# Attention heads: transposes of the probabilities and of the normalised outputs moved from TensorE to DMA, as f16 halves

## The chip, the cores and the metric

One core of one Trainium2 chip runs the whole program. The metric is the device time of one execution in microseconds (us), the median of the runs; lower is better.

## The reference

The input x is 8 batches of 256 rows and 256 columns. Its layer norm feeds two branches; their product is added to x. The attention branch is differential attention with 8 heads of two 128-wide query/key pairs and a 256-wide value, with a causal mask; the other branch is a top-2 mixture of 8 experts. Cut to what matters here:

```python
xn = layernorm(x)
qkv = xn @ Wqkv.T + b                       # q: 8 heads x 2 x 128, k: 4 x 2 x 128, v: 4 x 256 (each k, v for 2 heads)
p1 = softmax(mask(q[..., 0] @ k[..., 0].T * scale))
p2 = softmax(mask(q[..., 1] @ k[..., 1].T * scale))
p = p1 - lam * p2                           # 256 x 256 per head, causal
o = p @ v                                   # 256 x 256 per head
o = o * rsqrt(mean(o * o) + eps) * subln_w * (1 - lambda_init)
s = concat_heads(o) @ out_w.T + out_b
g = silu(moe_top2(xn))
out = x + s * g
```

## The kernel before

**Precision.** Every large product is made of f16 halves: a number is kept as a high half (its f16 rounding) and a low half (the f16 rounding of what is left), and `three` (L659 to L663) issues three matmuls for each product: high by high, low by high, high by low.

**Stages.** The span has an opening stage (layer norm, routing, the first weights), the head steps (about 50 to 560 us), the expert tiles (about 560 to 830 us) and the closing sum. The change lies in the head steps.

**Head steps.** There are 64 heads in all (8 batches by 8 heads, `n = b * NH + j`). Each engine runs its own fixed list of work for step (b, j), written out by hand; semaphores tie the engines together. Batch 0 is written out, batches 1 to 6 are a loop, batch 7 is written out with two more steps that empty the pipeline. In step n the engines do:

- TensorE: `score` of head n (L741) into banks 2 and 3 of PSUM; `transpose_p` of head n-1 (L761), three fp32 transposes of `pc` into bank 4 (`bPT`); one `proj` (L696), 12 matmuls of the projection for heads to come; `transpose_o` of head n-2 (L789), four fp32 transposes of `on` into bank 6 (`bOT`); the second `proj`; `weigh_values` of head n-1 (L774), 9 matmuls into bank 5 (`bPV`); `project_out` of head n-2 (L804), 12 matmuls into bank 7 (`bOUT`).
- ScalarE: `normalise` of head n-2 (L1051, reads `bPV`, writes `on`), `p_hi` of head n-1 (L1026, copies the transposed probabilities out of PSUM as f16), `project_hi`, `o_hi` of head n-2, `exponentials` of head n, `squares` of head n-1 (L1036, reads `bPV`), `project_hi`.
- VectorE: `out_coef` of n-2 (L1402), `maxima` of n (L1323), `p_lo` of n-1 (L1355), `negate` of n, `o_lo` of n-2 (L1346), `project_lo`, `combine` of n (L1364, writes `pc`), `mean_square` of n-1, `project_lo` (in odd steps the second is `v32`, L1215).
- GpSimd: `root` of n-1 (L596), `split` (L565, three operations on expert weights), in odd steps `value_lo` (L554).
- SyncE only issues DMAs. In the head steps its list is a loop of its own, `batch(b)`: it waits until the projections of the batch before are done, then loads `xT` (the 256 KB of transposed rows that the next projections read) and two pieces of expert weights, and stores the finished rows `so`.

`xT` has one buffer. The first projection that reads a new one is `proj(b, 6, 0)`, which waits for it:

```python
                if g == 0 and j == NH - 2 and i == 0:
                    eng.wait_ge(s_xT_in, b * 16 + 16)
```

`bPV` has one buffer too: `weigh_values` waits for `s_onorm`, that is until `normalise` has read the head before.

## Time and profile before

| what | value |
|---|---|
| runs of the kernel before | 861.57, 861.63, 863.67 us; median 861.63 us |
| the profiled execution, its own time | 863.13 us |
| its span in the trace | 861.4 us |
| busy share of the span: TensorE, its weight loads, VectorE, ScalarE, GpSimd | 86%, 69%, 70%, 54%, 42% |
| granted TensorE clock, mean over the span | 0.958 of full speed |
| instructions | 20,044 |
| DMA | 59.46 MB, 69 GB/s in the mean |

The profile shows one execution. Times within it are from the start of the span. A busy share is a mean over stages with different limits, so it is the head steps' own rows that count for this change.

### The profile page before, as it was taken

The numbers are of one execution on the slowest core, as the hardware profiler recorded it, in microseconds if no ns is written. First come the engines' busy times: TensorE is split into PE (matmuls) and PEld (weight loads), VectorE is DVE, ScalarE is ACT, GpSimd is POOL, SyncE is SP. The second block draws the span as 40 slices with busy tenths as digits, with TensorE's granted clock in tenths as the row PEclk, the third lists the DMA queues.
The fourth block names the chain that finished last, engine by engine and source line by source line (L and its number), as shares of the span: only waits on it lengthen the run. The fifth ranks groups of instructions, "written<-read, shape, count | busy, mean of one in ns | idle before, by whom it ended". The sixth has DMA issues, their size and how long they took to land. (4 is left out here: it accounts for less than half of the span.)

```text
span 861.4 us, 20044 instructions
## 1 busy us (share of the span) xinstructions
PE 736.9 (86%) x6338; PEld 591.1 (69%) x6339; DVE 600.7 (70%) x1381; ACT 467.8 (54%) x1376; POOL 365.0 (42%) x420
## 2 busy tenths in 40 slices
PE   0637898999999999999999998579999999999930
PEld 0525687888888888888888887446666667666620
DVE  6897778888888888888888888565344444434426
ACT  2824676777787777777777777452222222222211
POOL 3765776444444545444444577711111111111115
PEclk9987999999999999999999999879999999999985
DMA  9511231101110100111011111542111111111165
GB/s 316 209 35 44 75 126 58 36 13 46 46 33 12 46 33 16 42 46 34 12 46 46 35 48 34 209 165 93 41 44 39 37 43 43 37 38 46 33 216 193
DMA packets 25447, 59.46 MB, mean 69 GB/s; under 512 B 3585, under 2 KB 12929, under 8 KB 25153
## 3 DMA queue, kind: packets, MB, share of 16 engines
q1 hardware_dynamic: 20656, 47.63, 16.2%
q0 software_dynamic: 3744, 10.27, 3.3%
q10 hardware_dynamic: 1008, 1.07, 0.5%
q8 instruction: 22, 0.36, 0.2%
q14 instruction: 17, 0.13, 0.1%
HBM read 42.66 MB, written 16.29 MB: 68 GB/s over the span
## 5 line engine op out<-in xcount | busy, mean ns | idle before, releaser
L661 PE MATMUL PS<-W,WK 128*128 128x256 f16 (+1 forms) x618 | 169.9, 275 | 2.7 <-DVE WK L1471 2.1
L662 PE MATMUL PS<-W,WK 128*128 128x256 f16 (+1 forms) x618 | 169.7, 275 | 0.0
L663 PE MATMUL PS<-W,WK 128*128 128x256 f16 (+1 forms) x618 | 169.6, 274 | 0.0
L645 POOL DMA_INDIRECT y_dram<-WK x39 | 37.5, 961 | 229.8 <-DVE WK L1492 225.8
L661 PE MATMUL PS<-WK 128*128 128x256 f16 (+1 forms) x448 | 116.8, 261 | 16.9 <-ACT WK L1011 13.2
L603 POOL TENSOR_TENSOR rm<-ms,half_c 128x2 f32<-128x2 f32 x64 | 45.4, 709 | 191.5 <-DVE ms L1398 191.3
L663 PE MATMUL PS<-WK 128*128 128x256 f16 (+1 forms) x448 | 117.0, 261 | 0.0
L662 PE MATMUL PS<-WK 128*128 128x256 f16 (+1 forms) x448 | 116.9, 261 | 0.0
L1011 ACT ACTIVATE WK<-PS,ngm 128x128 f32<-128x128 f32 (+1 forms) x256 | 105.3, 442 | 20.2 <-DVE ngm L1343 20.2
L661 PE MATMUL PS<-WK,W 128*128 128x256 f16 x384 | 107.3, 280 | 3.7 <-issue 2.7
L662 PE MATMUL PS<-WK,W 128*128 128x256 f16 x384 | 107.5, 280 | 0.0
L663 PE MATMUL PS<-WK,W 128*128 128x256 f16 x384 | 107.5, 280 | 0.0
L1099 ACT ACTIVATE WK<-PS 128x768 f16<-128x768 f32 x39 | 31.6, 810 | 130.8 <-PE PS L877 130.8
L1471 DVE TENSOR_TENSOR WK<-PS,WK 128x768 f16<-128x768 f32 x39 | 37.3, 957 | 90.1 <-ACT WK L1099 90.1
L1060 ACT ACTIVATE WK<-PS,rc 128x256 f32<-128x256 f32 x128 | 53.6, 470 | 71.0 <-DVE rc L1411 71.0
L661 PE MATMUL PS<-GU,WK 128*128 x234 | 85.6, 366 | 6.9 <-issue 3.8
L1223 DVE SCALAR_TENSOR_TENSOR WK<-PS,qkb,WK 128x256 f16<-128x256 f32 x192 | 83.2, 474 | 3.7 <-ACT WK L997 2.8
L663 PE MATMUL PS<-GU,WK 128*128 x234 | 85.5, 366 | 0.0
L662 PE MATMUL PS<-GU,WK 128*128 x234 | 85.4, 365 | 0.0
L997 ACT ACTIVATE WK<-PS,qkb 128x256 f16<-128x256 f32 x192 | 81.8, 491 | 6.4 <-PE PS L663 6.4
L801 PE MATMUL PS<-ident,WK 128*128 128x128 f32 x256 | 42.6, 290 | 33.8 <-ACT WK L1060 33.4
L661 PEld LDWEIGHTS PS<-W,WK 128*128 128x128 f16 x618 | 61.1, 99 | 11.0 <-issue 3.7
(191 smaller groups left out, 1854.3 us busy)
## 6 DMA issues: line engine op xcount, KB each, us to landing
stage<-in_wgu SPq DMA_DIRECT2D x16, 704.0 KB, 4.0
WK<-xrow_dram SPq DMA_DIRECT2D x39, 129.0 KB, 2.1
GU<-in_wqkv SPq DMA_DIRECT2D x4, 1024.0 KB, 14.1
GU<-y_dram SPq DMA_DIRECT2D x8, 512.0 KB, 7.0
stage<-in_wd SPq DMA_DIRECT2D x4, 768.0 KB, 4.6
W<-in_wd SPq DMA_DIRECT2D x4, 768.0 KB, 6.7
GU<-in_x SPq DMA_DIRECT2D x4, 512.0 KB, 8.7
s_dram<-WK SPq DMA_DIRECT2D x8, 256.0 KB, 2.2
```

What stands on the lines that cost most here:

```text
L603: eng.tensor_tensor(rm[:, par, :], ms[:, par, :], half_c[:, 0:2], ALU.pow).then_inc(s_rms, 1)
L645: eng.indirect_dma_start(y_dram, bass.IndirectOffsetOnAxis(ap=xg[:, q, 256:257].bitcast(U32), axis=0), yy[:, q, :], None).then_inc(s_y_out ...
L661: nc.tensor.matmul(o, ah, bh, start=first, stop=False, **kw)
L662: nc.tensor.matmul(o, al_, bh, start=False, stop=False, **kw)
L663: return nc.tensor.matmul(o, ah, bl, start=False, stop=last, **kw)
L801: l = nc.tensor.transpose(bOT[:, (q * 2 + eb) * P:(q * 2 + eb + 1) * P], on[:, par, q, eb * P:eb * P + P], ident32[:, :])
L997: l = act(dst, bPJ[i][:, m * S:m * S + S], ACT.Identity, bias=qkb64[:, col:col + 1])
L1011: l = act(ee[:, par, m, c], bS[:, m, c], ACT.Exp, bias=ngm[:, par, q, m:m + 1], scale=SCALE, accum_out=rs[:, par, m, q:q + 1])
L1060: l = act(on[:, par, q, :], bPV[:, q * VD:q * VD + VD], ACT.Copy, scale=rc[:, par, q:q + 1])
L1099: act(hh[:, last, :], GUP[:, last, 0:768], ACT.Copy).then_inc(s_hhi, 1)
L1223: last = v.scalar_tensor_tensor(out=dst, in0=bPJ[i][:, m * S:m * S + S], scalar=qkb64[:, col:col + 1], in1=hi_, op0=ALU.add, op1=ALU.subtract)
L1471: v.tensor_tensor(hl[:, last, :], GUP[:, last, 0:768], hh[:, last, :], ALU.subtract).then_inc(s_hlo, 1)
```

## The change

Nothing of what is computed changes but where the transposes are made and in which precision they pass. `combine` writes `pc` (now one buffer) as before. ScalarE then makes the high half `ph` and VectorE the low half `pl` of it, still as rows, in the same step (`p_hi` after `squares`, `p_lo` after `mean_square`), and SyncE issues a transposing DMA for each, 128 by 384 f16, into `pth` and `ptl`. `ph` and `pl` have one buffer each. `normalise` writes the high half `onh` of the outputs straight from `bPV`, and `o_lo` now reads `bPV` as well and writes the low half `onl`, in two operations of 256 columns; two more transposing DMAs, 128 by 512 f16, make `oth` and `otl`. `project_out` runs one step later (a lag of 3 heads), so the last batch has three steps beyond its eight. Banks 4 and 6 are not used in the head steps. The DMAs that SyncE issued from `batch(b)` are now put behind the transposes in its steps (`beside`): `xT` for the next batch after `transpose_p` of j = 5, the weight pieces at j = 4 and 7, the store at j = 4. `s_load_turn` and `s_transpose_turn` are only counted, nothing waits for them.

```diff
-        pc = view(2 * 384).rearrange("p (b n) -> p b n", b=2)
-        pth = view(384, F16).rearrange("p (b n) -> p b n", b=2)
-        ptl = view(384, F16).rearrange("p (b n) -> p b n", b=2)
-        on = view(1024).rearrange("p (b q n) -> p b q n", b=2, q=2)
-        oth = view(512, F16).rearrange("p (b n) -> p b n", b=2)
-        otl = view(512, F16).rearrange("p (b n) -> p b n", b=2)
+        pc = view(384)
+        ph = view(192, F16)
+        pl = view(192, F16)
+        pth = view(384, F16).rearrange("p (b c t) -> p b c t", b=2, c=3)
+        ptl = view(384, F16).rearrange("p (b c t) -> p b c t", b=2, c=3)
+        onh = view(512, F16).rearrange("p (b q n) -> p b q n", b=2, q=2)
+        onl = view(512, F16).rearrange("p (b q n) -> p b q n", b=2, q=2)
+        oth = view(512, F16).rearrange("p (b c t) -> p b c t", b=2, c=4)
+        otl = view(512, F16).rearrange("p (b c t) -> p b c t", b=2, c=4)
...
-            for j in range(NH + 2):
+            for j in range(NH + 3):
                 step(B - 1, j)
...
+            def transpose_o(b, j):
+
+                n, par = b * NH + j, j % 2
+                if not has(n, 2):
+                    return
+                if pos(n - 3):
+                    eng.wait_ge(s_heads_out, n - 3)
+                    eng.sem_inc(s_load_turn, 1)
+                eng.wait_ge(s_onorm, n - 1)
+                eng.sem_inc(s_transpose_turn, 1)
+                eng.dma_start_transpose(oth[:, par, :, :], onh[:, par, :, :].rearrange("p q n -> p (q n)")).then_inc(s_oT_in[par], 16)
+                eng.wait_ge(s_olo, n - 1)
+                eng.sem_inc(s_transpose_turn, 1)
+                eng.dma_start_transpose(otl[:, par, :, :], onl[:, par, :, :].rearrange("p q n -> p (q n)")).then_inc(s_oT_in[par], 16)
+
+            def transpose_p(b, j):
+
+                n, par = b * NH + j, j % 2
+                if not has(n, 0):
+                    return
+                if pos(n - 1):
+                    eng.wait_ge(s_pv, n - 1)
+                    eng.sem_inc(s_load_turn, 1)
+                eng.wait_ge(s_phi, n + 1)
+                eng.sem_inc(s_transpose_turn, 1)
+                eng.dma_start_transpose(pth[:, par, :, :], ph).then_inc(s_pT_in[par], 16)
+                eng.wait_ge(s_plo, n + 1)
+                eng.sem_inc(s_transpose_turn, 1)
+                eng.dma_start_transpose(ptl[:, par, :, :], pl).then_inc(s_pT_in[par], 16)
...
+            def beside(b, j):
+
+                first, last = isinstance(b, int) and b == 0, isinstance(b, int) and b == B - 1
+                if j == 4 and not first:
+                    store_s(b - 1)
+                if not last:
+                    if j == 4 and not first:
+                        load_gu(b + 1, 0, b * 8 - 4)
+                    if j == 5:
+                        eng.wait_ge(s_proj, b * 16 + 16)
+                        eng.sem_inc(s_load_turn, 1)
+                        load_xT(b + 1)
+                    if j == 7 and not first:
+                        load_gu(b + 1, 1, b * 8)
+                    return
+                if j == 3:
+                    load_gu(0, 0, 8 * (B - 2) + 4)
+                if j == 5:
+                    load_gu(0, 1, 8 * (B - 2) + 8)
+                if j == 7:
+                    eng.wait_ge(s_gu_split, 8 * NE - 4)
+                    load_wd(0)
+                    eng.wait_ge(s_proj, 2 * NN)
+                    load_wd(1)
+                    load_wd(2)
+                    load_wd(3)
+
+            def step(b, j):
+                transpose_o(b, j)
+                transpose_p(b, j)
+                beside(b, j)
...
             load_gu(1, 0, 0)
+            load_gu(1, 1, 0)
             eng.wait_ge(s_xT_out, 16 * (B - 1))
...
-            def batch(b):
-                eng.wait_ge(s_proj, b * 16)
-                load_xT(b)
-                load_gu(b, 1, b * 8 - 8)
-                store_s(b - 1)
-                if not isinstance(b, int) or b + 1 < B:
-                    load_gu(b + 1, 0, b * 8 - 4)
...
-            batch(B - 1)
...
+            steps(eng, step)
...
-            def transpose_p(b, j):
-
-                n, par = b * NH + j, (j + 1) % 2
-                if not has(n, 1):
-                    return
-                eng.wait_ge(s_pcomb, n)
-                if pos(n - 1):
-                    eng.wait_ge(s_pThi, n - 1)
-                    eng.wait_ge(s_pTlo, n - 1)
-                for q in range(3):
-                    l = nc.tensor.transpose(bPT[:, q * P:q * P + P], pc[:, par, q * P:q * P + P], ident32[:, :])
-                l.then_inc(s_pT, 1)
-
             def weigh_values(b, j):
 
                 n, par, up = b * NH + j, (j + 1) % 2, (j - 1) // 2 % 2
                 if not has(n, 1):
                     return
-                eng.wait_ge(s_pThi, n)
-                eng.wait_ge(s_pTlo, n)
+                eng.wait_ge(s_pT_in[par], 32 * pairs(b, j, 1))
                 eng.wait_ge(s_vlo_ready, b * NG + (j - 1) // 2 + 1)
                 if pos(n - 1):
                     eng.wait_ge(s_onorm, n - 1)
+                    eng.wait_ge(s_olo, n - 1)
                 v = [(vh[:, up, t, :], vl[:, up, t, :]) for t in range(2)]
-                three(bPV[:, 0:VD], pth[:, par, 0:P], ptl[:, par, 0:P], *v[0], True, True)
-                three(bPV[:, VD:2 * VD], pth[:, par, P:2 * P], ptl[:, par, P:2 * P], *v[0], True, False)
-                l = three(bPV[:, VD:2 * VD], pth[:, par, 2 * P:3 * P], ptl[:, par, 2 * P:3 * P], *v[1], False, True)
+                three(bPV[:, 0:VD], pth[:, par, 0, :], ptl[:, par, 0, :], *v[0], True, True)
+                three(bPV[:, VD:2 * VD], pth[:, par, 1, :], ptl[:, par, 1, :], *v[0], True, False)
+                l = three(bPV[:, VD:2 * VD], pth[:, par, 2, :], ptl[:, par, 2, :], *v[1], False, True)
                 l.then_inc(s_pv, 1)
...
             def project_out(b, j):
 
-                n, par, hd = b * NH + j, j % 2, (j + NH - 2) % NH
-                if not has(n, 2):
-                    return
-                eng.wait_ge(s_oThi, n - 1)
-                eng.wait_ge(s_oTlo, n - 1)
-                if isinstance(n, int) and n == 2:
+                n, par, hd = b * NH + j, (j + 1) % 2, (j + NH - 3) % NH
+                if not has(n, 3):
+                    return
+                eng.wait_ge(s_oT_in[par], 32 * pairs(b, j, 3))
+                if isinstance(n, int) and n == 3:
...
             def step(b, j):
                 score(b, j)
-                transpose_p(b, j)
                 proj(b, j, 0)
-                transpose_o(b, j)
                 proj(b, j, 1)
                 weigh_values(b, j)
...
-            def p_hi(b, j):
-
-                n, par = b * NH + j, (j + 1) % 2
-                if not has(n, 1):
-                    return
-                eng.wait_ge(s_pT, n)
-                if pos(n - 2):
-                    eng.wait_ge(s_pv, n - 2)
-                act(pth[:, par, :], bPT[:, 0:384], ACT.Copy).then_inc(s_pThi, 1)
+                if not has(n, 0):
+                    return
+                eng.wait_ge(s_pcomb, n + 1)
+                if pos(n):
+                    eng.wait_ge(s_pT_in[1 - par], 32 * pairs(b, j, 1))
+                act(ph, pc, ACT.Copy).then_inc(s_phi, 1)
...
                 if pos(n - lag - 1):
-                    eng.wait_ge(s_oT, n - lag - 1)
+                    eng.wait_ge(s_oT_in[par], 32 * pairs(b, j, lag + 2))
                 for q in range(2):
-                    l = act(on[:, par, q, :], bPV[:, q * VD:q * VD + VD], ACT.Copy, scale=rc[:, par, q:q + 1])
+                    l = act(onh[:, par, q, :], bPV[:, q * VD:q * VD + VD], ACT.Copy, scale=rc[:, par, q:q + 1])
                 l.then_inc(s_onorm, 1)
 
             def step(b, j):
                 normalise(b, j, 2)
-                p_hi(b, j)
                 project_hi(b, j, 0)
-                o_hi(b, j)
                 exponentials(b, j)
                 squares(b, j)
+                p_hi(b, j)
...
-                eng.wait_ge(s_oThi, n - 1)
+                eng.wait_ge(s_onorm, n - 1)
                 if pos(n - 3):
-                    eng.wait_ge(s_heads_out, n - 3)
-                v.tensor_tensor(otl[:, par, :], bOT, oth[:, par, :], ALU.subtract).then_inc(s_oTlo, 1)
+                    eng.wait_ge(s_oT_in[par], 32 * pairs(b, j, 4))
+                for q in range(2):
+                    last = v.scalar_tensor_tensor(out=onl[:, par, q, :], in0=bPV[:, q * VD:q * VD + VD], scalar=rc[:, par, q:q + 1],
+                                                  in1=onh[:, par, q, :], op0=ALU.mult, op1=ALU.subtract)
+                last.then_inc(s_olo, 1)
...
+                n, par = b * NH + j, j % 2
+                if not has(n, 0):
+                    return
+                eng.wait_ge(s_phi, n + 1)
+                if pos(n):
+                    eng.wait_ge(s_pT_in[1 - par], 32 * pairs(b, j, 1))
+                v.tensor_tensor(pl, pc, ph, ALU.subtract).then_inc(s_plo, 1)
...
+                if pos(n):
+                    eng.wait_ge(s_phi, n)
+                    eng.wait_ge(s_plo, n)
                 for q in range(2):
                     c = slice(0, P) if q == 0 else slice(P, 3 * P)
-                    last = v.scalar_tensor_tensor(out=pc[:, par, c], in0=ee[:, par, 1, c], scalar=al[:, par, 1, q:q + 1],
...
-                if j % NH != 1 or (isinstance(b, int) and b * NH + j < NH):
+                if j % NH != 2 or (isinstance(b, int) and b * NH + j < NH):
...
-                p_lo(b, j)
                 negate(b, j)
                 o_lo(b, j)
                 project_lo(b, j, 0)
                 combine(b, j)
                 mean_square(b, j, 1)
+                p_lo(b, j)
                 project_lo(b, j, 1)
```

## Rows read from the trace of the kernel before

**Rows 1.** The page, part 1: busy time of each engine.

```profile
PE 736.9 (86%) x6338; PEld 591.1 (69%) x6339; DVE 600.7 (70%) x1381; ACT 467.8 (54%) x1376; POOL 365.0 (42%) x420
```

**Rows 2.** Busy time by stretch: PE, PEld, DVE, ACT, POOL, clock, DMA share, GB/s.

```profile
300.00:400.00 100.00, 95.87 (x923) 84.49 (x921) 85.04 (x228) 76.55 (x267) 46.69 (x60) 1.00 0.09 29
```

**Rows 3.** Timeline of PE, two steps: start, duration, line, tile, idle before.

```profile
398.62 0.22 PE L661 MATMUL PS<-WK 128*128 128x128 f16 x1
...
399.83 0.50 PE L771 MATMUL PS<-ident,WK 128*128 128x128 f32 x3
...
400.16 0.27 PE L661 MATMUL PS<-WK,W 128*128 128x256 f16 x1
...
401.65 0.66 PE L801 MATMUL PS<-ident,WK 128*128 128x128 f32 x4
...
405.75 0.22 PE L661 MATMUL PS<-WK 128*128 128x128 f16 x1
...
409.33 0.66 PE L801 MATMUL PS<-ident,WK 128*128 128x128 f32 x4 [0.57 <-ACT WK L1060]
...
409.83 0.27 PE L661 MATMUL PS<-W,WK 128*128 128x256 f16 x1
...
413.43 0.22 PE L661 MATMUL PS<-WK 128*128 128x128 f16 x1
```

**Rows 4.** Groups by form, 130 to 500 us: busy, mean ns, idle before.

```profile
L1343 DVE SCALAR_TENSOR_TENSOR ngm<-mx,lc 128x4 f32<-128x4 f32 x50 | 30.5, 611 | 0.0
...
L1411 DVE TENSOR_TENSOR rc<-rm,am 128x2 f32<-128x2 f32 x50 | 29.9, 598 | 4.2 <-POOL rm L603 3.0
...
L1362 DVE TENSOR_TENSOR WK<-PS,WK 128x384 f16<-128x384 f32 x50 | 27.9, 557 | 18.7 <-ACT WK L1033 18.7
...
L1033 ACT ACTIVATE WK<-PS 128x384 f16<-128x384 f32 x50 | 24.5, 490 | 0.0
```

**Rows 5.** Timelines of POOL and DVE in the same steps.

```profile
402.43 1.16 POOL L562 TENSOR_TENSOR WK<-WK 128x512 f16<-128x512 f32 x1
...
402.48 1.12 DVE L1343 SCALAR_TENSOR_TENSOR ngm<-mx,lc 128x4 f32<-128x4 f32 x1
...
408.33 1.01 DVE L1334 TENSOR_REDUCE mx<-PS 128x2 f32<-128x256 f32 x2
...
410.17 0.15 DVE L1343 SCALAR_TENSOR_TENSOR ngm<-mx,lc 128x4 f32<-128x4 f32 x1
...
411.52 0.86 DVE L1223 SCALAR_TENSOR_TENSOR WK<-PS,qkb,WK 128x256 f16<-128x256 f32 x2
...
412.99 0.75 DVE L1382 SCALAR_TENSOR_TENSOR WK<-WK,al 128x128 f32<-128x128 f32 x2
```

**Rows 6.** Timeline of ACT in the same steps: the squares.

```profile
412.37 0.48 ACT L1047 ACTIVATE WK<-PS,al 128x256 f32<-128x256 f32 x1
...
413.19 0.20 ACT L1047 ACTIVATION_READ_ACCUMULATOR WK<-PS,al 128x1 f32 x1
```

**Rows 7.** SP's timeline, then DMA queues (packets, MB, share) and issues (landing us).

```profile
411.48 0.33 SPq L399 DMA_DIRECT2D WK<-xT_dram  x1
...
q1 hardware_dynamic: 20656, 47.63, 16.2%
...
WK<-xrow_dram SPq DMA_DIRECT2D x39, 129.0 KB, 2.1
...
WK<-xT_dram SPq DMA_DIRECT2D x7, 256.0 KB, 2.7
```

**Rows 8.** Timeline of PE at a long wait in batch 0, and that stretch.

```profile
101.75 0.66 PE L801 MATMUL PS<-ident,WK 128*128 128x128 f32 x4 [3.03 <-ACT WK L1060]
...
100.00:110.00 10.00, 8.25 (x65) 6.90 (x66) 7.41 (x23) 6.84 (x23) 6.32 (x8) 0.83 0.18 66
```

**Rows 9.** Timeline of PE where the head steps end.

```profile
559.14 1.11 PE L801 MATMUL PS<-ident,WK 128*128 128x128 f32 x4 [4.27 <-ACT WK L1060]
...
561.76 0.58 PE L739 MATMUL PS<-ident,WK 128*128 128x128 f16 x4 [1.50 <-DVE WK L1353]
```

More of the change, by code:

```diff
@@ L234, in build @@
         GUP = PS[:, 0:6, :].rearrange("p (a b) n -> p a (b n)", a=2)
-        bPT, bPV, bOT, bOUT = (PS[:, i, :] for i in (4, 5, 6, 7))
+        bPV, bOUT = (PS[:, i, :] for i in (5, 7))
         s_x_in = [sem(f"s_x_in{i}") for i in range(XG)]
@@ L295, in build @@
         s_pcomb = sem("s_pcomb")
-        s_pT = sem("s_pT")
-        s_pThi = sem("s_pThi")
-        s_pTlo = sem("s_pTlo")
+        s_phi = sem("s_phi")
+        s_plo = sem("s_plo")
+        s_pT_in = [sem(f"s_pT_in{i}") for i in range(2)]
         s_pv = sem("s_pv")
@@ L304, in build @@
         s_onorm = sem("s_onorm")
-        s_oT = sem("s_oT")
-        s_oThi = sem("s_oThi")
-        s_oTlo = sem("s_oTlo")
+        s_olo = sem("s_olo")
+        s_oT_in = [sem(f"s_oT_in{i}") for i in range(2)]
+        s_load_turn = sem("s_load_turn")
+        s_transpose_turn = sem("s_transpose_turn")
         s_heads_out = sem("s_heads_out")
@@ L360, in has, with pairs @@
             return not isinstance(n, int) or 0 <= n - lag < NN
+        def pairs(b, j, lag):
+            return b * (NH // 2) + (j - lag) // 2 + 1
         def has_proj(n):
@@ L734, in xt @@
                     eng.wait_ge(s_xgT_ready, t * 4 + j)
-                if isinstance(t, int) and t * 4 + j == 0:
-                    eng.wait_ge(s_oThi, NN)
-                    eng.wait_ge(s_oTlo, NN)
                 for q in range(4):
@@ L783, in weigh_values, with project_out @@
                     eng.wait_ge(s_onorm, n - 1)
+                    eng.wait_ge(s_olo, n - 1)
                 v = [(vh[:, up, t, :], vl[:, up, t, :]) for t in range(2)]
[L785 to L787 removed]
+                three(bPV[:, 0:VD], pth[:, par, 0, :], ptl[:, par, 0, :], *v[0], True, True)
+                three(bPV[:, VD:2 * VD], pth[:, par, 1, :], ptl[:, par, 1, :], *v[0], True, False)
+                l = three(bPV[:, VD:2 * VD], pth[:, par, 2, :], ptl[:, par, 2, :], *v[1], False, True)
                 l.then_inc(s_pv, 1)
[L790 to L793 removed]
+            def project_out(b, j):
+                n, par, hd = b * NH + j, (j + 1) % 2, (j + NH - 3) % NH
+                if not has(n, 3):
                     return
[L795 to L811 removed]
+                eng.wait_ge(s_oT_in[par], 32 * pairs(b, j, 3))
+                if isinstance(n, int) and n == 3:
                     eng.wait_ge(s_wolo, 4)
@@ L816, in project_out @@
                     for eb in range(2):
-                        c = (q * 2 + eb) * P
-                        l = three(bOUT[:, q * D:q * D + D], oth[:, par, c:c + P], otl[:, par, c:c + P],
+                        c = q * 2 + eb
+                        l = three(bOUT[:, q * D:q * D + D], oth[:, par, c, :], otl[:, par, c, :],
                                   woh[:, 2 * hd + eb, :], wol[:, 2 * hd + eb, :],
@@ L1013, in exponentials, with p_hi @@
                 l.then_inc(s_exped, 1)
-            def o_hi(b, j):
+            def p_hi(b, j):
                 n, par = b * NH + j, j % 2
-                if not has(n, 2):
+                if not has(n, 0):
                     return
-                eng.wait_ge(s_oT, n - 1)
-                if pos(n - 3):
-                    eng.wait_ge(s_heads_out, n - 3)
-                act(oth[:, par, :], bOT, ACT.Copy).then_inc(s_oThi, 1)
-            def p_hi(b, j):
-                n, par = b * NH + j, (j + 1) % 2
-                if not has(n, 1):
-                    return
-                eng.wait_ge(s_pT, n)
-                if pos(n - 2):
-                    eng.wait_ge(s_pv, n - 2)
-                act(pth[:, par, :], bPT[:, 0:384], ACT.Copy).then_inc(s_pThi, 1)
+                eng.wait_ge(s_pcomb, n + 1)
+                if pos(n):
+                    eng.wait_ge(s_pT_in[1 - par], 32 * pairs(b, j, 1))
+                act(ph, pc, ACT.Copy).then_inc(s_phi, 1)
             def squares(b, j):
@@ L1377, in combine @@
                 eng.wait_ge(s_coef, n + 1)
-                if pos(n - 1):
-                    eng.wait_ge(s_pT, n - 1)
+                if pos(n):
+                    eng.wait_ge(s_phi, n)
+                    eng.wait_ge(s_plo, n)
                 for q in range(2):
                     c = slice(0, P) if q == 0 else slice(P, 3 * P)
-                    last = v.scalar_tensor_tensor(out=pc[:, par, c], in0=ee[:, par, 1, c], scalar=al[:, par, 1, q:q + 1],
+                    last = v.scalar_tensor_tensor(out=pc[:, c], in0=ee[:, par, 1, c], scalar=al[:, par, 1, q:q + 1],
                                                   in1=ee[:, par, 0, c], op0=ALU.mult, op1=ALU.add)
```

35 lines of the change are left out of this document (4 added, 31 removed).

## The prediction

> **What bounds the kernel now.** I read the page first: TensorE is busy for 86% of the span, VectorE for 70% [rows 1]. That is a mean, so the table by stretch came next: in a full 100 us of the head steps TensorE is busy for 95.9 us at the full clock (2.4 GHz), VectorE for 85.0, ScalarE for 76.6 [rows 2]. The timeline of TensorE says what a step is. Two steps, from the first score matmul at 398.62 to the one at 413.43, take 14.81 us, 7.40 us a step, and the groups by form count 50 steps in 370 us, the same 7.40 [rows 3, 4]. Between 409.83 and 413.43 stand 33 matmuls (12 of a projection, 9 of `weigh_values`, 12 of `project_out`) in 3.60 us: 0.109 us each. The score takes 1.21 us (398.62 to 399.83) [rows 3]. So what stays on TensorE is 1.21 + 45 x 0.109 = 6.12 us a step, and 7.40 - 6.12 = 1.28 us a step is transposes and waits before them, the 0.57 us for `normalise` included [rows 3].
>
> VectorE and ScalarE have little spare time, so the question is which ring of waits takes over when TensorE's list gets shorter. The neighbouring timelines show that `negate`, four elements wide, took 0.15 us in one step and 1.12 us in the other, where it ended with a GpSimd operation that ran from 402.43 to 403.59; its mean is 0.61, that of `out_coef` 0.60 [rows 4, 5]. VectorE operations of this kind stand still beside GpSimd's.
>
> **What the change removes.** Seven transposes a head leave TensorE: at most 1.28 us a step. Batches 1 to 7 (56 steps) run at this pace; in batch 0 TensorE waits for others (a wait of 3.03 us there, rows 8), so I count nothing for it. Ceiling of the gain: 56 x 1.28 = 72 us. The 0.6 us of `o_hi` goes too, from a ScalarE that is not the bound.
>
> **What it adds: a ring through `bPV`.** `weigh_values` now waits for `o_lo` of the head before, because `o_lo` reads `bPV`. And `p_hi` and `p_lo` of head n stand behind `squares` of n-1, in the same step. One turn of the ring is one step: `weigh_values`, `squares`, `p_hi`, `p_lo`, second `project_lo`, `out_coef`, `maxima`, `negate`, `o_lo`, `weigh_values`. By rows:
> - `weigh_values`: 9 x 0.109 and 0.17 until the last result is there (a matmul's 0.27 less 0.109) = 1.16 [rows 3]
> - `squares` 1.02, from 412.37 to 413.39 [rows 6]
> - `p_hi` 0.49, `p_lo` 0.56, by the same shapes read from PSUM [rows 4]
> - second `project_lo` 0.80 in even steps, 0.60 for `v32` in odd ones, mean 0.70; `maxima` 0.96 [rows 5]
> - `out_coef` 0.55 and `negate` 0.56, their means with GpSimd's share, less 0.05 of overlap [rows 4]
> - `o_lo`, two operations of 256 columns from PSUM like `project_lo`: 0.86 [rows 5]
> - three handoffs between engines at 0.05: 0.15.
>
> Together 7.01. `p_lo` now has both inputs in SBUF, and comes when GpSimd has just begun `root` and `split`: by the `negate` rows it may wait 0 to 0.97 us, and I take 0.3. That gives 7.3 us a step: 0.1 less than now, 56 x 0.1 = 6 us won of the 72. Bounds: 6.12 if neither this ring nor GpSimd bites (72 us won), 8.0 with the full wait of 0.97 at each step (34 us lost). That TensorE then idles about 1.2 us a step gains nothing.
>
> The row shows a VectorE operation with two SBUF inputs waiting out GpSimd's [rows 5]. The Trainium skill (SBUF — State Buffer, the shared port pair) says it as a rule: a VectorE operation with two SBUF inputs and a GpSimd operation that reads SBUF exclude each other for the whole instruction. By it `p_lo`, which read PSUM before, joins the waiting ones; without it the ring would be 7.0 and the gain 22 us. The trace agrees for `negate`.
>
> **What it adds: the transposing DMAs.** No row of before shows one, so I bound the time from issue to landing. The lower end is the shortest transfer of this size, 129 KB in 2.1 us [rows 7]. For the upper end: a block of 128 f16 columns of one partition is 256 bytes, so a half of the probabilities is 384 such rows, 24 per DMA engine, and a half of the outputs 32. The main queue's 20,656 packets took 16.2% of 16 engines' 861 us, 108 ns each [rows 7]. At that price, 24 x 0.108 = 2.6 on top of 2.1, so 4.7 us, and 5.6 for the outputs. I take 3.0, nearer the lower end, since 108 ns is the price of packets nine times as long. The ring through them is `p_hi` 0.49, `p_lo` 0.86 with its wait, landing t, `weigh_values` 1.16, `squares` 1.02, handoffs 0.2: 3.7 + t. At t = 3.0 it is 6.7, hidden under 7.3; it decides from t = 3.6, and each us beyond costs 56 us. The output halves have a step more and are hidden up to some 6 us.
>
> The Trainium skill (VectorE: DVE Perf Modes, The three transpose paths) gives 1309 ns for a 128x128 transpose by DMA. Taken as a whole landing, the sum stays as it is; taken once for each block of 128 columns in one queue, fourteen blocks a step would be an estimated 18 us, the rival of full queues below made worse. No row of before shows which.
>
> **What it moves: the load of xT.** Now SyncE issues it the moment the last projection of a batch is done, at 411.48, and it lands 2.7 us later, at 414.2, before the first projection that reads it at 414.98 [rows 3, 7]. After the change it stands in SyncE's list behind the transposes of step j = 5, thus behind `p_lo(5)`. `combine(5)` ends at 413.74, 0.3 into step 6 [rows 5]; `p_hi` (0.49) and `p_lo` (0.86) follow, then the issue of the transpose (0.35) and the load (2.7): it lands 4.7 us into step 6. TensorE wants it at 1.21: 3.5 us late. Behind it wait the second projection, `project_hi` and, in ScalarE's order, `exponentials`; since that would wait about 0.6 us for `negate` anyway, the ring loses 2.9 us. Seven loads: 20 us. Bounds: 2.0 each (14 us), if the ring catches up in the next steps, and 3.5 each (25 us). The other DMAs of that list (weights, `so`) have whole steps to spare.
>
> A wait of 3.03 us in batch 0 was followed by a stretch with a granted clock of 0.83, that is a share of it at 1.2 GHz [rows 8]. The xT wait is as long. A dip of 1.7 us over 10 us costs about as much once TensorE's step has little slack; I take 0.7 for each of seven, 5 us.
>
> **The end of the head steps.** TensorE waited 4.27 us for `normalise` of the last head, and the first expert transpose ran at 561.76 [rows 9]. Now `o_lo`, the issues, and only then the loads of the first expert tile (2.1 landing) follow `normalise`, and one more `project_out` (1.3) stands ahead: 0.9 + 1.1 + 2.1 + 1.3 = 5.4 against 2.7 now; 3 us.
>
> **Sum.** -6 + 20 + 5 + 3 = +22. The profiled execution took 863.1 (span 861.4), so 885; it lay 1.5 above the median of 861.6, so 884 by the median.
>
> **Rivals.**
> - Forecast: transposes land within 3.6 us, the ring through `bPV` holds the steps near 7.3 and xT costs 20 us. 862 to 905. Chance 0.50.
> - The other side: the bPV ring is shorter than my sum, since GpSimd's operations and VectorE's miss each other, with a step at 6.7. Then 56 x 0.7 = 39 won against 28 lost: 851; at 6.12 it is 818. For it speaks that my sum is all of single durations. Against it, `negate` and `out_coef` now lose 0.4 each. It decides from a step below 6.9. Chance 0.22.
> - Late landing: t = 4.7 gives 8.4 us a step, 56 x 1.0 = +56, and with xT and the end +28: 945. TensorE then idles over 2 us a step, near where its clock fell. 905 to 980. Chance 0.17.
> - The queues are full: at 108 ns a row, 112 rows per engine and step are 12.1 us, 56 x 4.7 = +263: about 1150. Against it: DMA share is 0.09 now [rows 2]. Chance 0.07.
> - It comes out even, gains and xT balancing: chance 0.04.
>
> **Range and chances.** Within 0.3% (2.6 us) is what cannot be told from no change. 848 to 945 leaves out the full queues, part of late landing and the far end of the short ring, some 2 in 10. The likeliest case's own range is 862 to 905. Slower 0.73, same 0.05, faster 0.22.
>
> **What would show it.** Steps of 7.2 to 7.4 us with a wait of about 1 us on TensorE ahead of `weigh_values`, released by `o_lo`, show the ring; released by a DMA, late landing. `p_lo` over 0.56 us in the mean shows GpSimd's share. Seven waits of about 3.5 us ahead of the projection of j = 6, released by the load of xT, show the moved load; if that load is issued before `p_lo(5)`'s transpose, or lands within 2 us of the step, that step is wrong. Landing times of the four transposes stand in the DMA issues. I am wrong altogether if TensorE stays over 95% busy in these steps.

## The result and the profile after

The changed kernel takes 897.0 us in the median of four runs (895.9 to 897.5), the kernel before 861.6 (861.1 to 863.7): a ratio of 1.040, 95% interval 1.039 to 1.042. It is slower by 35.4 us; the profiled spans are 895.3 and 861.4.

The page of the changed kernel, part 1, and its stretch of 300 to 400 us, to be set against [rows 1] and [rows 2]:

```profile
PE 703.1 (79%) x5890; PEld 550.4 (61%) x5891; DVE 595.6 (67%) x1445; ACT 444.5 (50%) x1312; POOL 369.4 (41%) x420
...
300.00:400.00 100.00, 82.23 (x768) 70.30 (x765) 76.77 (x220) 66.58 (x230) 46.80 (x58) 0.95 0.41 96
```

TensorE's own work fell by 34 us and its share from 86% to 79%; in the stretch every big engine is less busy than before and the clock is below 1. No engine is the bound: each of them waits. The starts of the score matmuls, read off TensorE's timeline, say where. Of the eight steps of a batch in the middle of the kernel, seven take 6.84 to 7.18 us (mean 7.01; before 7.41), and the one of j = 6 takes 12.9 to 14.2.

| profiled spans, us | before | after | difference |
|---|---|---|---|
| seven steps j = 6, batches 0 to 6 | 49.7 | 95.0 | +45 |
| everything else up to the last score | 490.6 | 473.3 | -17 |
| from the last score to the end | 321.1 | 327.0 | +6 |
| sum | 861.4 | 895.3 | +34 |

So the step is faster, as the smaller list of TensorE lets one hope (the gain lies in batches 1 to 6), and one step in eight eats that more than twice over. TensorE's timeline in the changed kernel at such a step (the idle time before the matmul and what ended it stand in brackets), SyncE's with the operations that it issues, and those of VectorE and ScalarE for the same head:

```profile
312.89 0.37 PE L711 MATMUL PS<-WK,W 128*128 128x256 f16 x1 [5.16 <-DMA WK<-xT_dram]
...
307.18 1.18 SPq L449 DMA_TRANSPOSE WK<-WK  x1
308.47 1.19 SPq L452 DMA_TRANSPOSE WK<-WK  x1
310.01 0.34 SPq L407 DMA_DIRECT2D WK<-xT_dram  x1
310.55 1.21 SPq L434 DMA_TRANSPOSE WK<-WK  x1
...
305.71 0.75 DVE L1392 SCALAR_TENSOR_TENSOR WK<-WK,al 128x128 f32<-128x128 f32 x2
307.23 0.56 DVE L1371 TENSOR_TENSOR WK<-WK 128x384 f16<-128x384 f32 x1 [0.38 <-ACT WK L1040]
...
306.57 0.52 ACT L1040 ACTIVATE WK<-WK 128x384 f16<-128x384 f32 x1 [0.25 <-DVE WK L1392]
...
315.65 0.84 ACT L1014 ACTIVATE WK<-PS,qkb 128x256 f16<-128x256 f32 x2 [5.87 <-PE PS L713]
```

Seven such waits stand in the trace, 5.16 to 5.70 us. Before, the same load was issued the moment the last projection had ended and landed before it was wanted [rows 7]. Now `combine(5)` ends at 306.46 and the load is issued at 310.01, 3.55 us later. Between them: `p_hi` to 307.09, the transpose of the high half, which keeps SyncE until 308.36, then that of the low half until 309.66, though `p_lo` was done at 307.79. The second column of SyncE's rows, the duration, is the lesson: a plain DMA holds it for 0.34 us, a transposing one for 1.2.

The cost isn't over with the wait. The busy times by stretch around it (PE, PEld, DVE, ACT, POOL, then the granted clock):

```profile
306.00:310.00 4.00, 1.73 (x21) 1.40 (x19) 3.59 (x11) 2.20 (x6) 3.02 (x4) 0.99 0.81 207
310.00:316.00 6.00, 3.11 (x15) 2.19 (x16) 0.98 (x3) 0.35 (x1) 1.28 (x2) 0.50 0.39 93
316.00:318.00 2.00, 2.00 (x17) 1.63 (x15) 0.88 (x2) 2.00 (x10) 0.00 (x0) 0.81 0.00 0
318.00:322.00 4.00, 4.00 (x44) 3.64 (x43) 3.38 (x11) 2.26 (x9) 2.02 (x3) 1.00 0.12 25
```

In the wait, from about 310 us on, TensorE's clock falls to 0.50, that is to 1.2 GHz; the projection that everybody wants next runs at half speed, and `project_hi` gets it at 315.65.

The DMA queue and the issues (packets, MB, share of 16 engines), the groups by form that answer to [rows 4], and an ordinary step with its transposes:

```profile
q1 hardware_dynamic: 143536, 77.02, 32.7%
...
WK<-WK SPq DMA_TRANSPOSE x256
...
L1360 DVE SCALAR_TENSOR_TENSOR WK<-PS,rc,WK 128x256 f16<-128x256 f32 x128 | 55.7, 475 | 1.8 <-ACT WK L1067 1.8
L1371 DVE TENSOR_TENSOR WK<-WK 128x384 f16<-128x384 f32 x64 | 35.8, 559 | 14.6 <-ACT WK L1040 13.7
L1349 DVE SCALAR_TENSOR_TENSOR ngm<-mx,lc 128x4 f32<-128x4 f32 x64 | 29.3, 458 | 2.2
L1421 DVE TENSOR_TENSOR rc<-rm,am 128x2 f32<-128x2 f32 x64 | 21.6, 337 | 2.2 <-POOL rm L653 2.2
...
273.41 1.20 SPq L452 DMA_TRANSPOSE WK<-WK  x1
...
275.93 0.27 PE L711 MATMUL PS<-WK 128*128 128x256 f16 x1 [0.74 <-DVE WK L1360]
```

The queue moved 122,880 packets more than before [rows 7], in 0.327 x 16 x 895.3 - 0.162 x 16 x 861.4 = 2,452 us of engine time: 20 ns a packet. The profile has no landing time for a transposing DMA, but the waits bound it: the low half of P was issued at 273.41 and used at 275.93, so it lands within 2.5 us.

At the end of the head steps, TensorE's waits, to be set against [rows 9], and SyncE's last issues ahead of them:

```profile
595.28 0.61 PE L786 MATMUL PS<-ident,WK 128*128 128x128 f16 x4 [11.75 <-DMA WK<-xrow_dram]
607.05 0.61 PE L711 MATMUL PS<-GU,WK 128*128 x1 [2.64 <-DVE WK L1328]
...
582.25 2.22 SPq L437 DMA_TRANSPOSE WK<-WK  x1
587.19 1.19 SPq L434 DMA_TRANSPOSE WK<-WK  x1
588.49 1.20 SPq L437 DMA_TRANSPOSE WK<-WK  x1
589.74 0.57 SPq L455 DMA_DIRECT2D stage<-in_wd  x1
590.42 1.79 SPq L503 DMA_DIRECT2D WK<-xrow_dram  x4
```

### The profile page after: what moved, and what is told of

Its sections match the earlier page's. It is cut to its first block and busy times, and to the rows that moved or that the text cites. A ratio compares the mean times of both kernels' runs of the same rounds, so it can differ in the third digit from the quotient of the medians.

```text
span 895.3 us, 19673 instructions
## 1 busy us (share of the span) xinstructions
PE 703.1 (79%) x5890; PEld 550.4 (61%) x5891; DVE 595.6 (67%) x1445; ACT 444.5 (50%) x1312; POOL 369.4 (41%) x420
## 5 line engine op out<-in xcount | busy, mean ns | idle before, releaser
L711 PE MATMUL PS<-W,WK 128*128 128x256 f16 (+1 forms) x618 | 172.5, 279 | 3.5 <-DVE WK L1481 2.1
L712 PE MATMUL PS<-W,WK 128*128 128x256 f16 (+1 forms) x618 | 172.5, 279 | 0.0
L713 PE MATMUL PS<-W,WK 128*128 128x256 f16 (+1 forms) x618 | 172.1, 278 | 0.0
L711 PE MATMUL PS<-WK,W 128*128 128x256 f16 x384 | 114.3, 298 | 40.8 <-DMA WK<-xT_dram 36.8
L712 PE MATMUL PS<-WK,W 128*128 128x256 f16 x384 | 114.5, 298 | 0.0
L713 PE MATMUL PS<-WK,W 128*128 128x256 f16 x384 | 114.1, 297 | 0.0
L1014 ACT ACTIVATE WK<-PS,qkb 128x256 f16<-128x256 f32 x192 | 79.9, 473 | 50.5 <-PE PS L713 50.5
L711 PEld LDWEIGHTS PS<-WK 128*128 128x128 f16 x448 | 44.7, 100 | 89.5 <-DMA WK<-WK 50.8
L1067 ACT ACTIVATE WK<-PS,rc 128x256 f16<-128x256 f32 x128 | 53.1, 466 | 59.6 <-DVE rc L1421 59.6
L1054 ACT ACTIVATE WK<-PS,al 128x256 f32<-128x256 f32 x128 | 59.4, 469 | 26.5 <-issue 20.9
```

Of the source, the lines that this page charges most:

```text
L711: nc.tensor.matmul(o, ah, bh, start=first, stop=False, **kw)
L712: nc.tensor.matmul(o, al_, bh, start=False, stop=False, **kw)
L713: return nc.tensor.matmul(o, ah, bl, start=False, stop=last, **kw)
L1014: l = act(dst, bPJ[i][:, m * S:m * S + S], ACT.Identity, bias=qkb64[:, col:col + 1])
L1054: l = act(junk[:, q, :], bPV[:, q * VD:q * VD + VD], ACT.Square, scale=al[:, par, 0, q:q + 1], accum_out=ss[:, par, q:q + 1])
L1067: l = act(onh[:, par, q, :], bPV[:, q * VD:q * VD + VD], ACT.Copy, scale=rc[:, par, q:q + 1])
```

## Experiments

Times are medians; the ratio is to the kernel before, run beside it on the same chip, with its 95% interval. "Batch" is eight steps in the middle of the kernel by the starts of the score matmuls: 59.25 before, 62.1 to 63.3 after.

**1. Is it the moved load? Move it back, two ways.** In the first the load of xT stands between the two calls of step j = 5, ahead of P's transposes; in the second it stands between the two issues inside `transpose_o`.

```diff
             def step(b, j):
                 transpose_o(b, j)
+                next_xT(b, j)
                 transpose_p(b, j)
                 beside(b, j)
```

> The changed kernel with one thing moved: in step j = 5 SyncE waits for the projections and issues the load of xT after transpose_o and ahead of transpose_p, instead of behind both. Theory of the moved load: the load is issued about 6.0 us into step 5, lands about 8.7, that is 1.7 us into step 6, and TensorE wants it at 1.2; the wait of 5.2 us shrinks to under 1, TensorE's clock stays up in step 6, the step falls from 13.3 to about 7.5, seven times 5.8 = 41 us less: about 856. Rival, that SyncE's list is full (four transposes at 1.2 us each to issue) and the long step 6 is that: the step stays over 10 us and the time over 875. Rival of the clock alone (the load itself costs little): no place for it here, it would also stay above 880.

> As the run before, but the load of xT stands between the two transposes of transpose_o in step j = 5. Theory of the moved load: issued about 4.7 us into step 5, it lands about 7.4, 0.4 us into step 6, before TensorE wants it: no wait for xT at all, step 6 at about 7.0 us, and the time 2 to 4 us below the run before, about 853. The low half of the outputs is issued 0.35 us later, which its spare step covers. If SyncE's list is full instead, the time stays over 875.

Measured: 867.8 us (ratio 1.007, 1.005 to 1.009), batch 58.1; and 862.5 (1.000, 0.998 to 1.001). One load's place gives back 29 and 35 us, less than the 41 and 44 that were expected. (The traced execution of the first kernel took 861.3, the fastest of its four.) A wait for xT stayed in both, 2.4 and about 2 us. In the second kernel:

```profile
347.62 0.34 SPq L415 DMA_DIRECT2D stage<-in_wgu  x1
348.16 1.20 SPq L441 DMA_TRANSPOSE WK<-WK  x1
349.73 0.34 SPq L407 DMA_DIRECT2D WK<-xT_dram  x1
...
353.52 0.27 PE L715 MATMUL PS<-WK,W 128*128 128x256 f16 x1 [1.76 <-DMA WK<-xT_dram]
...
348.00:352.00 4.00, 3.67 (x37) 3.17 (x37) 3.02 (x11) 2.78 (x11) 1.16 (x2) 1.00 1.04 277
```

The load was issued behind a transpose and 2.1 us behind a 704 KB load of weights; the DMA share beside it is full (1.04) and it landed 3.8 us after its issue, where 2.7 is usual. In batch 0 no weights are loaded at j = 4, and there the wait is 0.6 us in the first kernel and none in the second, which points to the weight load.

**2. The load ahead of both transposes, the weight load out of its way.**

```diff
-                    if j == 4 and not first:
+                    if j == 6 and not first:
                         load_gu(b + 1, 0, b * 8 - 4)
...
             def step(b, j):
+                if j == 5 and not (isinstance(b, int) and b == B - 1):
+                    eng.wait_ge(s_proj, b * 16 + 16)
+                    eng.sem_inc(s_load_turn, 1)
+                    load_xT(b + 1)
                 transpose_o(b, j)
```

> The changed kernel with the load of xT ahead of both transposes in step j = 5, and the 704 KB piece of expert weights, which SyncE issued at j = 4 just ahead of it, moved to j = 6. In the run with the load between the two output transposes TensorE still waited 1.8 to 2.2 us: xT was issued at 349.73 and there at 353.5, 3.8 us, with the DMA engines busy all the time. Theory that the weight piece ahead of it in the queue is the rest of that wait: xT lands 2.7 us after its issue, before TensorE wants it, step 6 falls from 8.8 to about 7.1 us, seven times 1.7 = 12 us: about 850. Rival, that the transposes slow the load down, or that SyncE issues them too slowly: a wait of over 1 us stays, about 858 to 862.

Measured: 854.3 us, ratio 0.990 (0.988 to 0.992). No wait for xT is left, all eight steps take 6.84 to 7.18, a batch 56.16. The two edits together are worth 42.7 us, all of the loss and 7 us more; 850 was expected. What each of the two gives alone was not run.

**3. The late load alone, in the kernel before.**

```diff
                 eng.wait_ge(s_proj, b * 16)
+                eng.wait_ge(s_pThi, b * 8 - 2)
                 load_xT(b)
```

> The kernel before, with only the load of xT made late: SyncE waits until p_hi of head 5 of the batch (which ScalarE makes in step 6, about 3.4 us into it) before it issues the load. No transposing DMA anywhere. Theory of the moved load: it lands about 6.1 us into step 6, TensorE waits some 4.6 us with a falling clock, and each of seven batches loses 5 to 6 us: about 862 + 38 = 900. Rival, that the loss of the changed kernel comes from the transposing DMAs that share the queue with the load: this kernel has none, and the load (2.7 us) is then mostly absorbed, under 875.

Measured: 899.4 us, ratio 1.042 (1.041 to 1.044). The kernel before, with no DMA transpose in it, loses as much by a late load as by the whole change:

```profile
317.67 0.37 PE L662 MATMUL PS<-WK,W 128*128 128x256 f16 x1 [4.72 <-DMA WK<-xT_dram]
```

**4. What is the clock's part?** TensorE is kept busy through the wait, with matmuls into an unused bank.

```diff
                 if g == 0 and j == NH - 2 and i == 0:
+                    for _ in range(48):
+                        nc.tensor.matmul(PS[:, 4, 0:S], maskl[:, :], wqh[:, 0, 0:S], start=True, stop=True)
                     eng.wait_ge(s_xT_in, b * 16 + 16)
```

> The changed kernel with 48 extra matmuls of 256 columns (about 5.2 us of them at the full clock, results unused, into bank 4, which nothing else uses there) ahead of each of TensorE's seven waits for xT. They fill the wait of 5.2 us and keep TensorE busy. Theory that half of the loss is the clock: in the changed kernel the granted clock is 0.50 of full speed from 310 to 316 us, which costs 2.5 to 3 us in each batch; with the clock kept up each step 6 falls from 13.3 to about 10.5 us, seven times 2.7 = 19 us less: about 878. Rival, that the wait itself is all of the loss and the slow matmuls are hidden behind ScalarE: no change, 895 to 900.

Measured: 883.9 us, ratio 1.024 (1.023 to 1.026), 13.1 us less than the changed kernel without them, where 19 was expected. The long step at 306 us falls from 13.3 to 11.45, and the granted clock stays at 1.00 through it:

```profile
310.00:316.00 6.00, 6.00 (x62) 5.27 (x60) 4.13 (x14) 4.44 (x17) 2.13 (x3) 1.00 0.08 16
```

Over the seven long steps that is 13.6 us, 1.9 each. So of the 6.5 us that a late load costs (45.3 / 7), at least 1.9 is the clock, since the extra matmuls may have outlasted the load: waste work made the kernel faster.

**5. The end of the head steps**, on top of experiment 2: the weights `wd` one step earlier, and the first four loads of expert rows ahead of the last heads' transposes.

> As the run before, and in the last batch SyncE issues the four down-projection pieces one step earlier (j = 6) and the first four expert tiles' rows ahead of the last output transposes, instead of behind them. Theory of the end: the wait of 11.2 us for the rows of the first expert tile shrinks to about 5 us (what normalise, o_lo and the transposes of the last head take), some 6 us less than the run before, about 844. Rival, that the wait is set by the last head's own chain or by the expert weights: less than 2 us.

Measured: 851.7 us, ratio 0.987 (0.985 to 0.990): 2.6 us, not 10. The loads are no longer late, but the last head's transposes are, first those of its probabilities, then those of its outputs. Ahead of the former stand 6 us of issues, four of them loads of 768 KB of weights each:

```profile
541.81 0.40 PE L711 MATMUL PS<-WK 128*128 128x256 f16 x1 [8.19 <-DMA WK<-WK]
553.53 0.40 PE L711 MATMUL PS<-W,WK 128*128 128x256 f16 x1 [4.95 <-DMA WK<-WK]
```

**6. Does the ring through `bPV` hold the ordinary steps?** On top of experiment 2, P times V goes into two banks in turn, so `weigh_values` waits for `o_lo` of the head two before.

```diff
-        bPV, bOUT = (PS[:, i, :] for i in (5, 7))
+        bPVS, bOUT = (PS[:, 5, :], PS[:, 4, :]), PS[:, 7, :]
...
-                if pos(n - 1):
-                    eng.wait_ge(s_onorm, n - 1)
-                    eng.wait_ge(s_olo, n - 1)
+                bPV = bPVS[par]
+                if pos(n - 2):
+                    eng.wait_ge(s_onorm, n - 2)
+                    eng.wait_ge(s_olo, n - 2)
```

> As the run with xT first, and weigh_values writes two PSUM banks in turn (5 and 4, which the transposes have left free), so that it waits for normalise and o_lo of the head two before. Theory of the ring through bPV: this ring, 7.01 us by the prediction and 7.01 measured in ordinary steps, is what holds them; with it gone the next ring is VectorE's and ScalarE's (exponentials 1.75, combine 1.15, p_hi 0.52, p_lo 0.56, second project_lo 0.7, out_coef 0.2, maxima 0.96, negate 0.4, handoffs 0.2 = 6.4), so 56 x 0.6 = 33 us less than the run with xT first, about 817. Rival of late landing: the transposes of the probabilities hold the steps (TensorE's weight loads were let go by a DMA in most steps), then the steps stay at 6.9 to 7.0 and the time within 6 us of the run with xT first.

Measured: 853.7 us, ratio 0.988 (0.986 to 0.990), a batch 56.14 to 56.16: the same to 0.02 us as with one bank. The ring that the prediction summed to 7.01 us isn't what makes a step 7.01 us long. With experiment 5's edits added it gave 851.5 (0.986, 0.983 to 0.988), where this was expected:

> xT first, the end reordered and two banks together. If the three parts are independent, about 811, 50 us below the kernel before. If steps of 6.4 us bring the landing of the transposes onto the path, each step loses what is missing, and the time lies above 820.

**7. Which ring, then?** Two candidates were left: VectorE and ScalarE in turn, or the landing of P's transposes, by which TensorE's waits now ended. On top of the two banks, the maxima are taken over a quarter of the columns (they only shift the exponents); then also P's high half is neither transposed nor used in the product; and the short maxima with one bank.

```diff
-                    c = slice(0, P) if q == 0 else slice(P, 3 * P)
+                    c = slice(0, P // 4) if q == 0 else slice(P, P + P // 2)
                     last = v.tensor_reduce(mx[:, par, q, :], bS[:, :, c], AX, ALU.max)
```

> This kernel is that of two banks in turn, with the maxima taken over a quarter of the scores (two reductions over 32 x 2 and 64 x 2 columns in place of 128 x 2 and 256 x 2), so its maxima are not those of the reference; nothing else changes. By the trace of two banks the reductions fall from 1.02 us a step to some 0.46. Theory (a ring of VectorE and ScalarE holds the ordinary steps: exponentials, combine, p_hi, p_lo, second project_lo, out_coef, maxima, negate, exponentials, 6.9 to 7.3 us in turn): steps fall from 7.02 us to 6.5 to 6.7, the time from 853.7 to about 831. Rival (the landing of P's transposes holds them: p_hi, two issues on SyncE, landing, weigh_values, squares, next p_hi, which I read as 6.55 to 6.8): the steps stay at 6.9 to 7.0, the time within 4 us of 853.7.

> The kernel of short maxima, and P's high half is no longer transposed: weigh_values takes the low half in both places, as many matmuls as before, so the head outputs are not the reference's. SyncE issues one transposing DMA of P in a step, at the end of p_lo, 0.7 us earlier than the low half's was. Theory: with the ring of VectorE and ScalarE shortened, the ring over P's landing is next; without the first issue it falls by 0.7 us, and steps go from 6.6 to 6.2 to 6.4 (TensorE's own list takes 6.12), the time about 14 us below that of short maxima. Rival (landing isn't next either, VectorE's list is): within 4 us of short maxima.

> The same short maxima (not the reference's) in the kernel with the xT load ahead of both transposes and one bank for P times V. Theory of the prediction (the ring through bPV takes 7.0 us, just under the one that holds): maxima are part of that ring too, so it falls to 6.5 and the time to within 4 us of short maxima with two banks. Rival (that ring is longer than its parts make it, by the waits for P's landing): steps of 6.8 to 7.0 and a time of 845 to 852.

Measured: 851.4 us (ratio 0.986, 0.983 to 0.990) with a batch of 56.16; 846.4 (0.981, 0.978 to 0.984) with 56.08; 850.7 (0.986, 0.982 to 0.990) with 56.10. The theory of each missed, as the batch would not move; the times of the first and the third lie where their rivals had them, that of the second between the two. Half a microsecond less of VectorE in each step became an idle half microsecond of VectorE, and a transpose less in each step nothing, outside the first and last batch. So in these kernels `maxima` are on no deciding ring, and neither is the landing of P: the reason that the first rival gave for its time was wrong. The trace of short maxima shows what is, ScalarE and VectorE in two steps (start, duration, line; the wait in brackets):

```profile
315.39 0.15 DVE L1422 TENSOR_TENSOR rc<-rm,am 128x2 f32<-128x2 f32 x1
...
319.24 0.18 DVE L1382 RECIPROCAL ri<-rs 128x4 f32<-128x4 f32 x1 [0.68 <-ACT WK L1029]
...
319.71 0.75 DVE L1393 SCALAR_TENSOR_TENSOR WK<-WK,al 128x128 f32<-128x128 f32 x2
...
321.05 0.56 DVE L1372 TENSOR_TENSOR WK<-WK 128x384 f16<-128x384 f32 x1 [0.20 <-ACT WK L1041]
321.78 0.88 DVE L1230 SCALAR_TENSOR_TENSOR WK<-PS,qkb,WK 128x256 f16<-128x256 f32 x2 [0.17 <-ACT WK L1015]
322.57 0.68 DVE L1431 SCALAR_TENSOR_TENSOR WK<-PS,ob_s 128x512 f32<-128x512 f32 x1
323.17 0.15 DVE L1422 TENSOR_TENSOR rc<-rm,am 128x2 f32<-128x2 f32 x1
...
316.05 0.82 ACT L1068 ACTIVATE WK<-PS,rc 128x256 f16<-128x256 f32 x2
316.76 0.84 ACT L1015 ACTIVATE WK<-PS,qkb 128x256 f16<-128x256 f32 x2
317.47 0.38 ACT L1029 ACTIVATE WK<-PS,ngm 128x128 f32<-128x128 f32 x1
...
320.50 0.52 ACT L1041 ACTIVATE WK<-WK 128x384 f16<-128x384 f32 x1 [0.28 <-DVE WK L1393]
320.93 0.82 ACT L1015 ACTIVATE WK<-PS,qkb 128x256 f16<-128x256 f32 x2
323.35 0.84 ACT L1068 ACTIVATE WK<-PS,rc 128x256 f16<-128x256 f32 x2 [1.61 <-DVE rc L1422]
```

Read it as a chain: `normalise` 316.05, first `project_hi` 316.76, exponentials 317.47, reciprocal and `combine` 319.24 to 320.46, `p_hi` 320.50, second `project_hi` 320.93 (it ends at 321.75, later than `p_lo`), second `project_lo` 321.78, rows out 322.57 (in one step of eight), `out_coef` 323.17, `normalise` 323.35. One link starts where the last ends. In every other step the chain runs from `p_hi` through `p_lo`, the sum `v32` and the values' high half on ScalarE to `normalise`; that is why `out_coef` at 315.39 does not let go the `normalise` of 316.05. It is a ring only by the order of the two lists: `out_coef` of head n-2 stands behind `p_lo` of n-1 on VectorE, the exponentials of n behind `normalise` of n-2 on ScalarE.

**8. Cut that ring by order alone.** On top of short maxima, the same instructions:

```diff
             def step(b, j):                      # ScalarE
-                normalise(b, j, 2)
                 project_hi(b, j, 0)
                 exponentials(b, j)
                 squares(b, j)
                 p_hi(b, j)
+                if j % 2 == 1:
+                    normalise(b, j, 1)
                 project_hi(b, j, 1)
+                if j % 2 == 0:
+                    normalise(b, j, 1)
...
             def step(b, j):                      # VectorE
-                out_coef(b, j, 2)
                 maxima(b, j)
...
                 p_lo(b, j)
+                out_coef(b, j, 1)
                 project_lo(b, j, 1)
```

> The kernel of short maxima with two banks, and out_coef and normalise of a head one place earlier: out_coef behind p_lo on VectorE (it stood behind the second project_lo and the rows out), normalise behind p_hi on ScalarE (behind the second project_hi where that isn't the values'), both of the head before instead of the head two before. The same instructions. The trace of short maxima shows each link of one ring starting at the end of the last: out_coef 315.39, normalise 316.05, project_hi 316.76, exponentials 317.47, combine 319.24, p_hi 320.50, p_lo 321.05, project_lo 321.78, rows out 322.57, out_coef 323.17; maxima and the landings end earlier than they are needed. Theory (this ring holds the steps at 7.02 us, in the changed kernel too): with normalise out of the way of the exponentials it falls by 0.4 and 0.7 us in turn, until the ring over P's landing (6.55 by its parts) takes over; steps of 6.5 to 6.7, the time 851 - 56 x 0.45 = 826 us, between 820 and 836. Rival (something else holds the 56.16 us of eight steps, such as SyncE's list or TensorE's): the steps stay, the time within 4 us of 851.

Measured: 845.95 us, ratio 0.981 (0.978 to 0.983), a batch 54.78. The time fell by 5.5 us, 25 were expected, and the two intervals of the ratio just touch; it is the batch that shows the effect. Of the edits since experiment 2, this is the only one that moved it by more than 0.1 us: by 1.38 us, 0.17 a step, where 0.45 was expected. The trace shows a new cost that is larger than what is missing. GpSimd and VectorE in one step of it:

```profile
315.20 0.70 POOL L653 TENSOR_TENSOR rm<-ms,half_c 128x2 f32<-128x2 f32 x1 [3.69 <-DVE ms L1412]
315.86 0.78 POOL L630 TENSOR_TENSOR GU<-stage,es_c 128x352 f32 x1
...
315.93 0.73 DVE L1425 TENSOR_TENSOR rc<-rm,am 128x2 f32<-128x2 f32 x1
```

`out_coef`, 0.15 us in the experiment before, now comes just after a 0.78 us operation of GpSimd has begun and ends with it, at 316.66: 0.58 us in the ring. In this step `normalise` (316.69) also still stands ahead of the exponentials (318.65). So this ring held the steps in the kernel of short maxima. For the other kernels of experiments 2, 6 and 7 and for the changed kernel, it was not cut; there it rests on the same length of the batch's ordinary steps and on the changed kernel's own trace, in which the same chain closes:

```profile
280.82 0.82 ACT L1067 ACTIVATE WK<-PS,rc 128x256 f16<-128x256 f32 x2
...
284.01 0.18 DVE L1381 RECIPROCAL ri<-rs 128x4 f32<-128x4 f32 x1 [0.38 <-ACT WK L1028]
...
288.12 0.84 ACT L1067 ACTIVATE WK<-PS,rc 128x256 f16<-128x256 f32 x2 [1.61 <-DVE rc L1421]
```

Between these rows stand `project_hi` 281.53, exponentials 282.24, `combine` 284.48, `p_hi` 285.26, second `project_hi` 285.69, second `project_lo` 286.54, rows out 287.33 and `out_coef` 287.93, with at most 0.05 us between the end of one and the start of the next. What holds the steps of experiment 8 at 54.78 / 8 = 6.85 was not looked for further.

## Why the prediction was right, and where it was not

It said slower, by 22 us, from a late load of xT that outweighs a small gain per step. The sign and what makes it, a late load that outweighs a small gain, are as measured. The sizes of the parts are each off, partly against each other: -17 for -6, +45 for +25, +6 for +3. That the total is off by 13 us only is in part luck.

- **What stays on TensorE, 6.12 us a step.** Consistent with steps of 7.01 that hold waits of 0.6 to 0.9 us ahead of `weigh_values`.
- **The ring through `bPV`, 7.01 plus 0.3.** This step failed. The steps are 7.01 us, and in the changed kernel `o_lo` does end TensorE's last wait in them (L1360 above, 0.74 us), which is the very sign that the prediction named for this ring; yet with two banks the batch stays to 0.02 us. TensorE's wait was slack: it ran up to the pace of ScalarE and VectorE. The sum ran only over what belongs to one head, and left out the rings that the order of two in-order lists closes: `normalise` and `project_hi` ahead of the exponentials, 1.4 us, stand in none of its terms. That its total agrees with the measured step is chance.
- **`p_lo` waits 0.3 us for GpSimd.** It measured 559 ns in the mean of its 64 instructions, as before (557), so no wait. It begins first, and GpSimd's next multiply stretches instead, in a queue with time to spare: 0.95 us where `p_lo` ran 0.32 us into it (`p_lo` at 279.09, L630 at 279.33), 0.78 where it ran 0.16 into it (272.32). `out_coef` and `negate` fell by themselves, in the mean of all 64 from 596 to 337 ns and from 556 to 458; the shortest of either take 0.15 and 0.16. The Trainium skill (SBUF — State Buffer, SBUF: two separate sides) says that of a VectorE operation with two SBUF inputs and a GpSimd operation that reads SBUF the one that starts first holds the shared port pair for the whole instruction and the other waits; the trace agrees in kind: in experiment 8 `out_coef`, the second to come, paid 0.58 us.
- **Landing of a transpose, 3.0 us.** At most 2.5, and hidden, as forecast; experiment 7 took one away and the steps stayed. The bound of 108 ns a packet, by which the queues might have filled, was five times too high: 20 ns. The Trainium skill (Advanced Engine Details and Errata, X-Bar Transpose (TRN2)) calls transposing DMAs on this chip as fast as regular ones. For the transfer the trace is near that (at most 2.5 us against 2.1 for a plain load of 129 KB), for the engine that issues it not (1.2 against 0.34). The Trainium skill's 1309 ns for a 128x128 block (VectorE: DVE Perf Modes, The three transpose paths), weighed in the prediction, can't be counted once per block in this queue: fourteen blocks went through a step of 7.0 us.
- **The moved load, 20 us.** The mechanism was right and three sizes were not. It took 0.35 us for an issue of a transpose, the price of a plain DMA; it is 1.2, and two of them stand ahead of the load. From the end of `combine(5)` to the issue it had 1.7 us, measured 3.55; TensorE's wait is 5.2 instead of 3.5. It let the ring lose less than the wait (2.9); the long step lost more, 6.5 each with the clock's part.
- **The clock, 0.7 us for each load.** At least 1.9 by experiment 4. The prediction scaled the dip of batch 0 (0.83 over 10 us); here the clock was at 0.50 from 310 to 316 us and at 0.81 until 318, and the first work behind the wait is the projection that the other engines wait for.
- **The end, +3 us.** +6. The issues there, too, must be counted in SyncE's time: two transposes, a load of weights and four loads of rows are 5.0 us from 587.19 to 592.2, before the rows land.

## What to carry to other kernels

A queue that issues DMAs is an engine with a busy time of its own: read what each kind of issue occupies, and keep the one load whose consumer is near ahead of everything that waits for data. Where engines run in-order lists, follow the chain through the neighbours in each list, not only through one item's data; a ring is proved by cutting it, not by a sum that agrees. And TensorE's wait of 5.2 us was paid twice here, once as the wait and once in the clock after it.

## What was not expected of the hardware

- A transposing DMA of 128 x 384 or 128 x 512 f16 holds its issuing engine for 1.18 to 1.31 us in 247 of the 256 issues and for 1.45 to 2.56 in the other nine (the row at 582.25 above is one, behind four loads of weights).
- Its packets, some 240 bytes each, took 20 ns of a DMA engine each. The queues moved 96 GB/s in the stretch of 300 to 400 us, 29 before [rows 2], and one transpose less in each step left the batch at 56.08 us for 56.16 (experiment 7).
- Matmuls without use during a wait of 5 us gave back 1.9 us each time.
- Where a VectorE operation with both inputs in SBUF and a GpSimd one met, the one that came second took longer: GpSimd's multiply 0.95 us for 0.78, a VectorE operation of two elements per partition 0.73 us for 0.15.
